# Tile-by-tile scan of the second half, three expert slots a step, and an expert's add one step behind its downs

### What does this kernel compute?

```python
# attention part, on layernorm(x)
xn = rmsnorm(x); delta_lo, B, C = split(xn @ x_proj_w.T)      # 8, 64, 64 columns
delta = softplus(delta_lo @ dt_proj_w.T + dt_proj_b); A = -exp(A_log)
# in chunks of 64 tokens, state h [128 features x 64], zero at the start of each chunk
h = exp(delta * A) * h + delta * B * xn
y = (h * C).sum(over the 64 states)
x = x + layernorm((y + xn * D) @ out_proj_w.T)
# expert part, on z2 = layernorm(x)
gate = softmax(z2 @ w_gate.T); cw = gate, kept for the top 2 of 8 experts
h = gelu(z2 @ W1[e] + b1[e])       # 128 -> 512, for all 8 experts
x = x + layernorm(sum over e of cw[e] * (h @ W2[e] + b2[e]))
```

### What was edited?

The second half is scanned tile by tile: all eight groups of tile 2 in steps 32 to 47, all of tile 3 in 48 to 63 (before: four groups of both tiles, then the other four of tile 2, then of tile 3). Slots are counted for each tile, from a step of its own, three a step beside the scan and two a step behind it. Steps 38 to 63 take 76 slots, where steps 36 to 63 took 56. The larger ring of four h banks, and the second bank for downs, which were for tiles 2 and 3, are for tile 3 alone. VectorE adds an expert one step behind its downs, not two, and behind that step's product instead of ahead of it. The constants of the closings are set anew.

```diff
--- before.py
+++ after.py
@@ -48,7 +48,7 @@
 TCHUNKS = P // CHUNK
 
 
-TOGETHER = (7, 4)
+TOGETHER = (7, 0)
 
 
 def scan_order():
@@ -111,13 +111,16 @@
 HIDDEN_RING = 8
 
 DOWN_LAG = 3
-SLOTS_ALL = TILES * UNITS + DOWN_LAG
-LATE_UNITS = HTILES * UNITS
-LAST_SLOTS = [(q + 1) * KT - 1 + DOWN_LAG for q in range(TILES * EXPERTS)]
+FREE_TILE = TILES - 1
+LATE_UNITS = FREE_TILE * UNITS
+LAST_SLOTS = [(e + 1) * KT - 1 + DOWN_LAG for e in range(EXPERTS)]
 
 
 WARM = (5, 5, 5, 8, 4)
 
 DVE_MASKS = 13
 DVE_ZEROS = 1280
@@ -254,7 +257,7 @@
 
         def experts_bank(j, e):
 
-            return drive[0] if j >= HTILES and e % 2 else y_bank
+            return drive[0] if j >= FREE_TILE and e % 2 else y_bank
 
         def up_bank(unit):
 
@@ -704,9 +707,9 @@
                         turn_weights(j)
                     if i == BIAS_AT[j]:
                         start_acc(j)
-                for s in slots_at(i):
-                    if s < TILES * UNITS:
-                        gelu(s)
+                for j, s in slots_at(i):
+                    if s < UNITS:
+                        gelu(j * UNITS + s)
 
         @block.tensor
         def _(pe):
@@ -864,8 +867,8 @@
                 pe.wait_ge(hidden_ready, unit + 1)
                 if k == 0:
 
-                    wait_for(pe, expert_added, j * EXPERTS + e - (1 if j > HTILES or j == HTILES and e > 0 else 0))
-                    if j == HTILES and e == 1:
+                    wait_for(pe, expert_added, j * EXPERTS + e - (1 if j == FREE_TILE and e > 0 else 0))
+                    if j == FREE_TILE and e == 1:
 
                         pe.wait_ge(scanned, STEPS)
                 nc.tensor.matmul(experts_bank(j, e)[:, 0:DIM], hidden[:, unit % HIDDEN_RING, :], w_down[:, e, k, :],
@@ -928,13 +931,13 @@
                     if i == BIAS_AT[j]:
                         show_bias(j)
 
-                for s in slots_at(i):
-                    if s < TILES * UNITS:
-                        up(s)
-                for s in slots_at(i):
+                for j, s in slots_at(i):
+                    if s < UNITS:
+                        up(j * UNITS + s)
+                for j, s in slots_at(i):
                     if s in LAST_SLOTS:
                         for k in range(KT):
-                            down(LAST_SLOTS.index(s) * KT + k)
+                            down(j * UNITS + LAST_SLOTS.index(s) * KT + k)
 
         @block.vector
         def _(dve):
@@ -1183,12 +1186,12 @@
             for i in range(1, LAST):
                 if i < STEPS:
                     scan(i)
+                if i <= STEPS:
+                    product(i - 1)
                 for j in range(TILES):
                     for e in range(EXPERTS):
                         if i == add_at(j, e):
                             add_expert(j, e)
-                if i <= STEPS:
-                    product(i - 1)
                 if i == CB_REST_AT:
                     cb_rest_of(1)
                 if i == SOFT_POS_AT:
@@ -1229,39 +1232,43 @@
 CB_REST_AT, SOFT_POS_AT, B_SLOTS_AT, U_SLOTS_AT = 7, 4, 10, 16
 CB_LO_AT, STEP_SIZES_AT, U_REST_AT, U_LO_AT = 6, 3, 9, 11
 
-ATTEND_AT = (31, 41, 57, 67)
+ATTEND_AT = (31, 41, 51, 67)
 ATTEND_FIRST = 1
-STATS_AT = (32, 43, 59, 70)
-POOL_ATTN_AT = (30, 41, 58, 68)
-MID_AT = (33, 44, 61, 72)
-POOL_MID_AT = (32, 43, 60, 71)
-ENTER_AT = (34, 45, 63, 74)
-Z2_AT = (34, 46, 64, 77)
-GATE_AT = (35, 49, 65, 79)
-LOGITS_AT = (37, 50, 65, 78)
-POOL_GATE_AT = (35, 50, 67, 83)
-WEIGHTS_AT = (39, 55, 67, 81)
-COMBINE_AT = (40, 56, 69, 84)
-BIAS_AT = (40, 56, 73, 89)
+STATS_AT = (33, 43, 53, 70)
+POOL_ATTN_AT = (32, 42, 52, 68)
+MID_AT = (34, 44, 55, 72)
+POOL_MID_AT = (33, 43, 54, 71)
+ENTER_AT = (35, 45, 57, 74)
+Z2_AT = (35, 46, 58, 77)
+GATE_AT = (36, 47, 59, 79)
+LOGITS_AT = (38, 48, 60, 78)
+POOL_GATE_AT = (37, 47, 59, 79)
+WEIGHTS_AT = (40, 50, 62, 81)
+COMBINE_AT = (41, 51, 63, 82)
+BIAS_AT = (41, 51, 63, 83)
 
 FOLD_AT = 66
 
-SLOTS_FROM = 36
 FIRST_Z2_AFTER = 86
-SLOTS_BESIDE, SLOTS_ALONE = 8, 2
-ADD_LAG = 2
-def first_slot(i):
-    beside = (min(i, STEPS) - SLOTS_FROM) * SLOTS_BESIDE // 4
-    return min(max(beside + max(i - STEPS, 0) * SLOTS_ALONE, 0), SLOTS_ALL)
+SLOTS_FROM = (38, 49, 60, 78)
+SLOTS_BESIDE, SLOTS_ALONE = 3, 2
+def first_slot(j, i):
+    since = SLOTS_FROM[j]
+    beside = max(min(i, STEPS) - since, 0) * SLOTS_BESIDE
+    alone = max(i - max(since, STEPS), 0) * SLOTS_ALONE
+    return min(beside + alone, UNITS + DOWN_LAG)
 
 
 def slots_at(i):
-    return range(first_slot(i), first_slot(i + 1))
+    return [(j, s) for j in range(TILES) for s in range(first_slot(j, i), first_slot(j, i + 1))]
+ADD_LAG = 1
 
 
 def done_at(j):
@@ -1272,7 +1279,7 @@
 
 def add_at(j, e):
 
-    return next(i for i in range(4 * STEPS) if (j * EXPERTS + e + 1) * KT - 1 + DOWN_LAG in slots_at(i)) + ADD_LAG
+    return next(i for i in range(4 * STEPS) if (j, LAST_SLOTS[e]) in slots_at(i)) + ADD_LAG
 
 
 def finish_stats_at(j):
```

### Where does the old version spend its time?

One profiled execution on the slowest core, in us unless ns is written; L12 is line 12 of the kernel. 1 busy time (PEld: TensorE's weight loads), 2 busy tenths in 40 slices (PEclk: granted clock), 3 DMA queues, 4 the chain that ended last, 5 costly groups with the idle time before them and its releaser, 6 DMA issues.

```text
span 207.7 us, 3238 instructions; the slowest of 8 cores (203.9 to 207.7 us)
## 1 busy us (share of the span) xinstructions
PE 179.6 (86%) x1023; PEld 123.7 (60%) x1023; DVE 167.2 (80%) x321; ACT 102.2 (49%) x263; POOL 100.1 (48%) x94
## 2 busy tenths in 40 slices
PE   4895598858979999966989989996999699999990
PEld 1453343313354543643658867775887599999990
DVE  5469899999999899669799999999979965352323
ACT  2179596699429975404222233332213256666660
POOL 7308405867747577431545746792554563031001
PEclk9999955555555555585599999999599879999998
DMA  5002039120000068000000000000000000000000
GB/s 85 24 19 27 14 55 319 54 24 0 0 0 11 17 168 231 21 12 0 3 0 0 0 0 3 2 2 3 13 2 0 3 0 0 17 2 0 16 0 13
DMA packets 9465, 6.02 MB, mean 29 GB/s; under 512 B 2264, under 2 KB 8424, under 8 KB 9448
## 3 DMA queue, kind: packets, MB, share of 16 engines
q1 hardware_dynamic: 9448, 5.82, 11.4%
HBM read 4.96 MB, written 0.46 MB: 26 GB/s over the span
## 4 chain that ended last, share of the span: by engine, by line
PE 34%; DVE 21%; issue 12%; ACT 4%; DVEq 0%; POOLq 0%; POOL 0%; ACTq 0%
DVE state L1056 9%; PE h_bank L858 7%; PE drive L778 6%; PE y_bank L871 6%; DVE term L1072 5%; PE misc L820 5%; PE c_rows L797 3%; ACT decay L615 3%; PE drive L871 2%; PE drive L858 1%; DVE attn_shift L1094 1%; PE c_rows L858 1%; DVE ffn_acc L1143 1%; DVE gate_p L1116 1%; PE misc L838 1%
## 5 line engine op out<-in xcount | busy, mean ns | idle before, releaser
L528 POOL TENSOR_TENSOR y_acc<-y_acc,term 128x512 f32<-128x512 f32 x56 | 71.1, 1272 | 37.8 <-DVE term L1072 37.4
L1056 DVE TENSOR_TENSOR_SCAN state<-decay,drive 128x512 f32<-128x512 f32 x64 | 77.6, 1213 | 4.2 <-PE drive L778 3.4
L778 PE MATMUL drive<-b_spread,u_rows 128*128 128x128 bf16 x256 | 55.1, 406 | 9.6 <-DVE state L1056 5.9
L649 ACT ACTIVATE hidden<-h_bank,late 128x128 f32<-128x128 f32 x96 | 30.7, 364 | 50.4 <-PE h_bank L858 50.1
L615 ACT ACTIVATE decay<-delta,a_neg 128x252 f32<-128x252 f32 (+1 forms) x88 | 45.4, 591 | 9.1 <-DVE state L1056 7.4
L778 PEld LDWEIGHTS drive<-b_spread,u_rows 128*128 128x128 bf16 x256 | 33.8, 154 | 23.6 <-DVE state L1056 15.2
L1072 DVE TENSOR_TENSOR term<-state,c_rows 128x512 f32<-128x512 f32 x56 | 37.2, 664 | 0.0
L858 PE MATMUL h_bank<-z2T,w_up 128*128 128x128 f32 x192 | 34.8, 308 | 0.0
L797 PE MATMUL c_rows<-c_sb,chunk_rows 12*128 12x512 bf16 (+1 forms) x64 | 32.5, 507 | 1.2 <-DVE term L1072 1.2
L858 PEld LDWEIGHTS h_bank<-z2T,w_up 128*128 128x128 f32 x192 | 27.8, 208 | 5.5 <-issue 3.1
L871 PE MATMUL y_bank<-w_down,hidden 128*128 128x128 f32 x192 | 27.1, 287 | 1.2 <-DVE ffn_acc L1143 0.8
(11 more groups left out here) (153 smaller groups left out, 173.3 us busy)
## 6 DMA issues: line engine op xcount, KB each, us to landing
w_up<-in_W SPq DMA_DIRECT2D x1, 2048.0 KB
w_down<-in_W SPq DMA_DIRECT2D x8, 256.0 KB
b_spread<-b_rep SPq DMA_DIRECT2D x48, 8.0 KB
x_in<-in_x SPq DMA_DIRECT2D x2, 128.0 KB, 3.2
out<-z_tok SPq DMA_DIRECT2D x4, 64.0 KB, 1.6
c_parts_dram<-cb_part SPq DMA_DIRECT2D x2, 96.0 KB, 2.4
c_sb<-c_parts_dram SPq DMA_DIRECT2D x6, 32.0 KB
late<-in_late SPq DMA_DIRECT2D x1, 160.5 KB, 3.7
```

What stands on the lines that cost most here:

```text
L528: nc.gpsimd.tensor_tensor(sums, sums, term[:, a % TERM_RING, :, :], ALU.add).then_inc(term_added, 1)
L649: nc.scalar.activation(hidden[:, unit % HIDDEN_RING, :], up_bank(unit)[:, 0:P], ACT.Gelu, bias=b_up[:, e, k:k + 1]).then_inc(hidden_ready, 1)
L778: last = nc.tensor.matmul(to[:, n, :, :], u_rows[:, h * HBLOCKS + q, :], b_spread[k][:, :, q, first:first + GROUP], start=True, stop=True)
L1056: nc.vector.tensor_tensor_scan(state[:, i % STATE_RING, :], decay[:, decay_slot(h, g), w, :, :].rearrange("p n t -> p (n t)"), drive[i % 2 ...
```

### What were the times without the change?

| | before |
|---|---|
| median of 3 runs | 209.53 us (209.21 to 210.54) |
| profiled execution, its own time | 209.48 us |
| its span (slowest core) | 207.7 us (cores 203.9 to 207.7) |
| mean granted TensorE clock of the cores | 0.79 to 0.83 |
| busy, share of the span | PE 86%, DVE 80%, ACT 49%, POOL 48% |
| scan, L1056 | 64 of 1213 ns; product, L1072: 664 ns |
| expert add, L1143 | 338 ns |
| GELU, L649 | 364 ns |
| attention of one tile on PE, L820, full clock | 0.42 us for the first plane, 1.98 us for the other eight |
| 130 to 140 us | PE 10.00, DVE 9.96 us busy, granted clock 1.00 |
| 140 to 150 us | PE 8.44, DVE 9.62 us busy, granted clock 0.73 |
| 180 to 190 us | PE 10.00, DVE 4.16 us busy, granted clock 1.00 |

### What did the forecast say?

From step 38 VectorE bound the scan and TensorE the tail; after the change TensorE would bind beside the scan too. Terms -8.9 + 6.8 + 1.5 - 0.6 = -1.2 took 209.5 to about 208.0 us, range 203 to 213.5.

### Faster or slower?

Run time went up by 9.2%.

| | before | after |
|---|---|---|
| time, median | 209.75 us (4 runs) | 229.05 us (4 runs, 228.56 to 229.97) |
| ratio after / before | | 1.092, 95% interval 1.084 to 1.100 |
| profiled execution, its span (slowest core) | 209.48, 207.7 us | 228.56, 226.8 us |
| stage: start of scan 38 to end of scan 63, slowest core | 62.6 us | 84.9 us |
| the same, median of the eight cores | 62.2 us | 82.4 us |

The account below looks back on a forecast made before the run.

Parts of the forecast that it names:

- three slots turn the binding engine from VectorE to TensorE: Beside the scan, steps 38 to 63: a step needs 2.37 us of TensorE against about 1.9 of VectorE, so TensorE binds.
- the three ups: Each step beside the scan: three ups through two h banks, the third waiting for the first one's GELU, take about 0.95 us.
- The term for the closings: Beside the scan: unabsorbed VectorE work (two tiles' gates, a finish, five more adds) adds perhaps 1.5 us.
- the prediction's own sum: Whole kernel: -8.9 (tail) + 6.8 (stage) + 1.5 (closings) - 0.6 (start) = -1.2 us.
- the tail would be 8.9 us shorter: Behind the scan: 40 matmuls of 0.22 us leave the tail, 8.9 us; changed waits and gate hiding there taken as even.
- The rival with coupled engines: At each closing TensorE and VectorE wait for each other, 5 us or more beyond 1.5: 213 us; slower by over 1%, 0.27.
- The start: Before scan 38: gains 0.6 us, tile 0's statistics coming behind the next scan, though the last decays are wanted at step 36.

### Why was the prediction wrong?

The forecast was 208.0 us (203 to 213.5), slightly faster; 229.05 was measured. The kernel is slower because the stage, steps 38 to 63, takes 82.4 us instead of 62.2 (medians of the cores), while the tail behind it gives back only 2.4. The main cause of the measured outcome is the pace of three slots a step through two h banks: it makes TensorE the binding engine beside the scan, at 2.72 us a step where VectorE needs about 1.9. With the pace alone put back to two slots, steps 38 to 63 fell from 82.4 to 71.0 us, 11.4 of the 20.2 us that they had gained. The second cause is the new places of the closings (the attention, statistics, gate and bias of a finished tile): with them put back as well, on the kernel with two slots and the old add, the stage fell from 69.7 to 62.9 us. The rest of the stage is small: the add's place 1.4 us, scan order and slots counted per tile together 0.7. These shares belong to the order in which the parts were undone.

They are also shares of the stage. In the whole time the order of the two causes is the other way round, because the slower pace sends 56 matmuls back into the tail, which grew by 10.6 us. Putting the pace back lowered the ratio to the kernel before from 1.092 to 1.071, about 4 us; putting the closings back lowered it from 1.067 to 1.024, about 9 us. So the work that three slots a step drew into the stage cost there about what it saved behind it, 11.4 against 10.6 us. With pace, add and closings all put back the kernel took 215.18 us and still lacked about 5 us, in its tail: its slots, counted per tile from step 38, put 16 matmuls fewer beside the scan than the kernel before.

Point by point:

- That three slots turn the binding engine from VectorE to TensorE was right. The full-clock steps of the trace after are TensorE's (3.02 us with downs, 2.12 without). With the third up moved behind the downs, nothing else changed, the kernel took 222.80 us, 6.3 us less, and a step with downs took 2.51 us where the downs had no add to wait for.
- **The term of the sum that was mis-sized is the three ups.** Through two banks they were put at 0.95 us a step; they take 1.27. In part the mistake is one of reading: 0.68 us from one pair of ups to the next was taken from the chain of waits, whose pieces can start later than the instructions they belong to. The pair is at 169.22 in the chain and at 169.06 in the timeline, the next at 169.90 in both: 0.84 us, and an attention matmul stands between the two pairs. The trace after shows the third up starting 0.95 us after the first and holding its place 0.32 more. 0.32 us over 26 steps is 8 us.
- **A term that was missing is the half clock.** The sum used full-clock durations for all 26 steps. In the kernel before, scan 44 starts 15 to 16 us after scan 38, in the kernel after 23 to 25 us: from 100 to 112 us seven of eight cores have a granted clock of 0.50. In this stretch three ups take 2.05 us and four downs 1.92 on the slowest core, so a step with downs takes 5.07 us from drive to drive, one without 3.37.
- **The term for the closings, 1.5 us, was too small.** Combine, bias and the next attention in one step wait for VectorE, then ScalarE, then ScalarE again (0.94, 0.35 and 0.45 us at two slots a step); behind such a halt the matmuls ran at half clock (four downs 1.91 us), and VectorE then waited 2.63 us for its drive. Putting the closings back was worth 6.7 us of the stage at two slots. At three slots, with the slots begun two steps later, spreading them gave only 1.7 us of the stage, which fits that TensorE's steps bind there anyway.
- These three terms overlap and are not to be added. An estimate from the prediction's own sum: with 1.27 us for the ups the stage would be 69.4 + 8.3 + 1.5 = 79.2 us. It measured 82.4, which leaves 3.2 us for the half clock and the closings, and the slowest core's stage, 84.9 us, lies 2.5 above that median.
- That the tail would be 8.9 us shorter was wrong: it is 2.4 us shorter. But for the moved matmuls it was taken as even, tile 2's two-bank waits against those of tile 1 that fall away. In it, tile 2's experts now run at two banks (0.53 us more for four units, five times), and the last tile's combine holds TensorE for 3.00 us, since 58 slots and no longer 75 stand there to hide the gate. The kernel before shows no such wait.
- The rival with coupled engines, priced at 213 us, pointed the right way and was far too cheap. In its narrow form, that VectorE loses by an add one step behind its downs, it was wrong: with the add two steps behind again the kernel took 232.77 us, 3.7 more. VectorE's 15.6 us of waits for adds in the stage are read as TensorE's lateness. The longest of them, 4.6 us for the bias at tile 0's first add, is a collision of slots and closing; with the slots begun two steps later that add still waited, 3.98 us for its downs behind the next tile's attention (3.25 us, against 2.06 at full clock), and the kernel took 228.08 us.
- The start was right: scan 38 was to come 0.6 us earlier and came 0.8 earlier on the slowest core (0.3 by the medians of the cores); the last decays, now wanted at step 36, held VectorE for 1.66 us there, and the statistics one scan later outweighed that: VectorE's wait for the attention, 3.56 us before, is 1.85 after.
- That the scan order costs nothing, which the sum took for granted, held: alone, on the kernel before, it gave 211.19 against 211.41 us.

What stays open: how much of the closings' 6.7 us is the clock and how much the waits themselves, as no run held the clock. Part of it, about 2.6 us, is VectorE's work for tile 2's gate that the new places draw into the stage. Open too is why the clock stayed at half longer in the kernel after: no run changed the clock alone.

### What carries over to other kernels?

Moving work from a tail into a stage that is bound by another engine pays only up to the slack of the whole chain there: compare the new time of a step on the moved engine, waits for its own buffers included, with the binding engine's step. With n buffers, the matmul n + 1 of a burst waits for the whole round trip of the first (here 0.95 us for a GELU of 0.36), so a burst should be no longer than its buffers, or other matmuls belong between; here that was worth 6 us. Take distances between instructions from the timeline, not from the merged chain, and price every step at the granted clock of its own stretch.

### What did the hardware show that was not expected?

The clock came back late although TensorE's records are nearly full. The windows of two cores of the same execution of the kernel after, core 0 first, then core 1 (columns: us, busy us of PE, PEld, DVE, ACT, POOL, granted clock, DMA share, GB/s):

```profile
106.00:112.00 6.00, 5.97 (x24) 4.70 (x25) 4.27 (x12) 1.82 (x5) 2.76 (x3) 0.50 0.00 0
112.00:118.00 6.00, 4.97 (x30) 3.07 (x28) 2.63 (x5) 1.51 (x5) 1.13 (x1) 0.89 0.00 0
```

```profile
106.00:112.00 6.00, 5.93 (x23) 4.47 (x23) 4.52 (x12) 2.03 (x6) 2.93 (x3) 0.50 0.00 0
112.00:118.00 6.00, 5.17 (x19) 3.48 (x18) 2.06 (x3) 1.41 (x5) 0.61 (x2) 0.50 0.00 0
```

From 106 to 112 us TensorE was busy 5.9 of 6 us on both, at a granted clock of 0.50, its level of 1.2 GHz. Core 0 rose to 2.4 GHz about 1 us after 112 us. Core 1 followed more than 7 us later (from 118 to 124 us its clock is 0.76), and their stages took 81.0 and 84.9 us. In this execution the two cores that came back last, 1 and 6, have the longest stages and spans, and so set the kernel's time. The Trainium skill (TensorE: Matmul & The Clock Gate, section "What's actually happening") says that the array's default is half rate and that activity releases it. The return to 2.4 GHz behind busy stretches agrees with that; why it took one core 7 us longer than another with the same program no run here shows. In the kernel before, with lighter steps at the same place, the eight cores had 0.50 to 0.81 from 100 to 106 us and 0.87 to 1.00 from 106 to 112.
